# Attention in a graph and expert kernel: negated maximum in one instruction, softmax division in PSUM, probability sums placed anew

### Which function is being tuned?

```python
h = _layernorm(x, ln1_g, ln1_b)
q = (h @ wq + bq).reshape(B, S, N_HEADS, dk)
k = (h @ wk + bk).reshape(B, S, N_HEADS, dk)
v = (h @ wv + bv).reshape(B, S, N_HEADS, dk)
scores = jnp.einsum('bqhd,bkhd->bhqk', q, k) / np.sqrt(dk).astype(np.float32)
attn = jax.nn.softmax(scores, axis=-1)
ctx = jnp.einsum('bhqk,bkhd->bqhd', attn, v).reshape(B, S, D)
x = x + ctx @ wo + bo
```

### What does the change do?

The negation is folded into the reduction and the buffer nm goes. The reciprocal is written back to bank 7 and the division reads it there, so the buffer rden goes too. SUM_KT shrinks from 12 to 11 key tiles and PE_KT grows from 4 to 5. VectorE keeps its sums only in the last unit; in the others GpSimd does all 10 additions (it did 9, VectorE 2). RING_STEPS are new, and the first row sum of a unit waits for the divide of the one before.

```diff
--- before.py
+++ after.py
@@ -134,13 +134,11 @@
 
         WG16 = scratch[:, 2048:2048 + KT * (WA + WB)].bitcast(F16).rearrange("p (s k n) -> p s k n", s=2, k=KT)
         wsl16 = scratch[:, 3584:3584 + KT * P].bitcast(F16).rearrange("p (s k n) -> p s k n", s=2, k=KT)
-        rden = scratch[:, 2048:2560]
         p_sum = scratch[:, 0:2048]
         qk32 = scratch[:, 4608:5632].rearrange("p (b n) -> p b n", b=2)
         yT = scratch[:, 2048:2048 + KT * CAP].rearrange("p (k n) -> p k n", k=KT)
         gt = sb("gt", [P, PAIR, 8])
         mx = sb("mx", [P, 16, 2, 2])
-        nm = sb("nm", [P, 16])
         nm16 = sb("nm16", [P, 16], F16)
         small = gv[:, :, :, :].rearrange("p a b c -> p (a b c)")
 
@@ -273,9 +271,8 @@
         UNITS = (HEADS // 4) * (N // QC)
 
 
-        SUM_KT = (0, 1, 2, 3, 4, 6, 8, 9, 10, 12, 13, 14)
-        PE_KT = (5, 7, 11, 15)
-        DVE_SUMS = (5, 10)
+        SUM_KT = (0, 1, 2, 3, 5, 6, 8, 9, 11, 12, 14)
+        PE_KT = (4, 7, 10, 13, 15)
         SUM_OPS = len(SUM_KT) - 1
         STEPS = 4 * T
         PAIRS = 32
@@ -287,8 +284,8 @@
 
 
 
-        RING_STEPS = (0, 2, 3, 4, 5, 6, 7, 8, 9, 13, 14, 16, 17, 20, 22, 24, 26, 29, 29, 32, 34, 34, 37, 37,
-                      41, 41, 45, 45, 48, 49, 50, 53, 53, 57, 57, 62)
+        RING_STEPS = (0, 1, 2, 4, 5, 7, 10, 11, 15, 16, 19, 19, 21, 25, 26, 28, 29, 31, 33, 34, 34, 36, 37, 39,
+                      41, 42, 44, 46, 47, 47, 49, 50, 52, 54, 55, 59)
         assert len(RING_STEPS) == len(RING)
 
         def ring_at(n):
@@ -567,8 +564,6 @@
 
             for u in range(UNITS - 1):
                 for i in range(1, len(SUM_KT)):
-                    if i in DVE_SUMS:
-                        continue
                     if i == 1 and u > 0:
                         pool.wait_ge(den_done, u)
                     elif i > 1:
@@ -814,7 +809,7 @@
                 if kt == 0 and u > 0:
                     pe.wait_ge(ctx_saved, u)
                 if kt == PE_KT[0] and u > 0:
-                    pe.wait_ge(sums_inverted, 4 * u)
+                    pe.wait_ge(ctx_kept, u)
                 for h in range(4):
                     ins = mm(B[6][h * DK:(h + 1) * DK, :], V[:, kt, (4 * g + h) * DK:(4 * g + h + 1) * DK],
                              PT[:, kt % PTK, h * QC:(h + 1) * QC], start=(kt == 0), stop=(kt == T - 1))
@@ -1414,25 +1409,23 @@
                     h = i // 8
                     hs = slice(4 * h, 4 * h + 4)
                     dve.wait_ge(max_read, m + 1)
-                    link(v.tensor_reduce(nm[:, hs], mx[:, hs, :, :].rearrange("p n a b -> p n (a b)"), AX.X, ALU.max))
                     if u > 0:
                         dve.wait_ge(max_turned, 4 * (u - 1) + h + 1)
-                    v.tensor_scalar(nm16[:, hs], nm[:, hs], -1.0, None, ALU.mult).then_inc(negmax, 1)
+                    v.tensor_reduce(nm16[:, hs], mx[:, hs, :, :].rearrange("p n a b -> p n (a b)"), AX.X, ALU.max,
+                                    negate=True).then_inc(negmax, 1)
 
             def invert_sums(u, q):
 
                 dve.wait_ge(den_done, u + 1)
-                if u > 0 and q == 0:
-                    dve.wait_ge(ctx_kept, u)
                 part = slice(q * P, (q + 1) * P)
-                v.reciprocal(rden[:, part], B[7][:, part]).then_inc(sums_inverted, 1)
+                v.reciprocal(B[7][:, part], B[7][:, part]).then_inc(sums_inverted, 1)
 
             def divide_ctx(u):
                 g, c = u // NC, u % NC
                 dve.wait_ge(sums_inverted, 4 * (u + 1))
                 dve.wait_ge(ctx_saved, u + 1)
                 part = xT[:, g, c * QC:(c + 1) * QC]
-                v.tensor_tensor(part, part, rden, ALU.mult).then_inc(ctx_kept, 1)
+                v.tensor_tensor(part, B[7], part, ALU.mult).then_inc(ctx_kept, 1)
 
             def sum_probs(u, i):
 
@@ -1533,10 +1526,10 @@
                         invert_sums(u - 1, DIVIDE_STEPS.index(n))
                     if n == DIVIDE_STEPS[-1] and u > 0:
                         divide_ctx(u - 1)
-                    for i in range(1, len(SUM_KT)) if u == UNITS - 1 else DVE_SUMS:
-                        if n == 4 * SUM_KT[i] + 5:
-                            sum_probs(u, i)
                     if u == UNITS - 1:
+                        for i in range(1, len(SUM_KT)):
+                            if n == 4 * SUM_KT[i] + 5:
+                                sum_probs(u, i)
                         for stage, first in ((sum_x2, STATS_STEP), (norm_x2, NORM_STEP), (rank, TOP_STEP), (give_slots, SLOT_STEP)):
                             if stage_of(n, first) is not None:
                                 stage(stage_of(n, first))
@@ -1546,7 +1539,7 @@
                 dve.wait_ge(sums_inverted, 4 * (UNITS - 1) + q + 1)
                 dve.wait_ge(ctx_saved, UNITS)
                 part = xT[:, g, c * QC + q * P:c * QC + (q + 1) * P]
-                v.tensor_tensor(part, part, rden[:, q * P:(q + 1) * P], ALU.mult).then_inc(last_ctx_kept, 1)
+                v.tensor_tensor(part, B[7][:, q * P:(q + 1) * P], part, ALU.mult).then_inc(last_ctx_kept, 1)
 
             sum_x2(CHUNKS - 1)
             norm_x2(CHUNKS - 1)
```

### What does the profiler show before the change?

How to read it: one execution, slowest core, us unless ns; L and a number is a source line. 1 busy time by engine, 2 the same in 40 slices (tenths; PEclk the granted TensorE clock), 3 DMA queues, 4 the chain that set the end, 5 groups by cost and what they waited for, 6 DMA issues and landing times.

```text
span 1071.3 us, 15075 instructions
## 1 busy us (share of the span) xinstructions
PE 906.3 (85%) x5504; PEld 444.7 (42%) x5504; DVE 849.0 (79%) x1308; ACT 597.0 (56%) x1056; POOL 540.2 (50%) x316
## 2 busy tenths in 40 slices
PE   2989888887879799898998989898978763899995
PEld 1768777776544222222222222222233232555553
DVE  5769999999668888889798988989768683676762
ACT  1456555565424566565766656566654442666762
POOL 2035555553223476566686666676656824511212
PEclk9989999999989899898999999999998685999998
DMA  7713228000042200000000200000000024556400
GB/s 279 209 32 127 80 83 249 2 2 2 18 101 59 59 1 1 1 1 1 2 1 1 79 1 1 1 1 1 1 1 1 35 103 153 198 200 213 145 25 30
DMA packets 53053, 66.84 MB, mean 62 GB/s; under 512 B 17548, under 2 KB 45671, under 8 KB 50932
## 3 DMA queue, kind: packets, MB, share of 16 engines
q1 hardware_dynamic: 50036, 60.10, 17.9%
q0 software_dynamic: 2944, 5.77, 1.5%
HBM read 44.94 MB, written 16.39 MB: 57 GB/s over the span
## 4 chain that ended last, share of the span: by engine, by line
PE 46%; DVE 36%; issue 9%; ACT 3%; POOL 3%; DMA 2%; SPq 1%; POOLq 0%; DVEq 0%; ACTq 0%
DVE mx L1411 10%; PE wide L787 7%; PE B L819 7%; PE B L803 7%; PE B L975 6%; PE wide L961 5%; DVE scratch L1290 4%; DVE scratch L1296 3%; DVE T L1435 2%; PE B L808 2%; DVE scratch L1302 2%; PE B L749 2%; DVE scratch L1428 2%; PE B L727 2%; DVE nm L1420 1%
## 5 line engine op out<-in xcount | busy, mean ns | idle before, releaser
L1156 ACT ACTIVATE R<-B 128x512 f32<-128x512 f32 x512 | 288.3, 596 | 197.0 <-PE B L803 190.6
L1411 DVE TENSOR_REDUCE mx<-wide 128x2 f32<-128x1024 f32 x256 | 300.7, 1213 | 65.8 <-PE wide L787 64.9
L577 POOL TENSOR_TENSOR scratch<-scratch,R 128x2048 f32<-128x2048 f32 x56 | 253.9, 4534 | 110.7 <-ACT R L1156 69.4
L803 PE MATMUL B<-R 97*128 97x512 f16 x512 | 187.5, 401 | 12.2 <-ACT R L1156 9.2
L787 PE MATMUL wide<-R 96*128 96x512 f16 x512 | 152.0, 393 | 30.9 <-DVE mx L1411 23.6
L819 PE MATMUL B<-R 128*32 128x512 f32 x1024 | 144.2, 638 | 0.0
L803 PEld LDWEIGHTS B<-R 97*128 97x128 f16 x512 | 45.2, 99 | 200.6 <-ACT R L1156 129.2
L727 PE MATMUL B<-R,scratch 128*128 128x257 f16 x768 | 127.6, 275 | 0.0
L513 POOL TENSOR_TENSOR scratch<-R,neg_sr 128x512 f32<-128x512 f32 x64 | 72.6, 1140 | 88.8 <-DVE scratch L1302 60.6
L724 PE MATMUL B<-R,scratch 128*128 128x258 f16 x256 | 70.5, 275 | 35.2 <-DVE scratch L1302 26.3
L626 POOL DMA_INDIRECT out_dram<-R x32 | 30.6, 957 | 111.6 <-DVE R L1577 104.3
(11 more groups left out here) (163 smaller groups left out, 1364.7 us busy)
## 6 DMA issues: line engine op xcount, KB each, us to landing
R<-in_adj_dram SPq DMA_DIRECT2D x8, 2048.0 KB, 9.5
R<-in_L_ffn_w_dram SPq DMA_DIRECT2D x16, 1024.0 KB, 7.1
R<-R SPq DMA_DIRECT2D x36, 128.0 KB, 2.3
moe_x<-blank SPq DMA_DIRECT2D x1, 3212.5 KB
moe_in<-blank SPq DMA_DIRECT2D x1, 3200.0 KB
R<-moe_x SPq DMA_DIRECT2D x8, 385.5 KB
T<-moe_in SPq DMA_DIRECT2D x8, 384.0 KB
XI<-in_x_dram SPq DMA_DIRECT2D x4, 512.0 KB, 6.2
```

The costliest lines, as they stand in the source:

```text
L577: nc.gpsimd.tensor_tensor(p_sum, PT[:, SUM_KT[0] % PTK, :] if i == 1 else p_sum, PT[:, SUM_KT[i] % PTK, :], ALU.add).then_inc(p_summed, 1)
L803: mm(B[4 + m % 2], k_stack[0:HROWS + 1, 4 * g + h, kt * P:(kt + 1) * P], q_stack[0:HROWS + 1, 4 * g + h, c * QC:(c + 1) * QC], start=True, ...
L1156: A(PT[:, kt % PTK, h * QC:(h + 1) * QC], B[4 + m % 2], ACT.Exp, scale=SCALE).then_inc(p_made, 1)
L1411: v.tensor_reduce(mx[:, i // 2, i % 2, :], wide[k % 2][:, :].rearrange("p (a n) -> p a n", a=2), AX.X, ALU.max).then_inc(max_read, 1)
```

### What were the times without the change?

| | before |
|---|---|
| median of 3 runs | 1069.96 us (1069.09 to 1073.99) |
| span of the profiled execution | 1071.3 us |
| PE busy (matmuls) | 906.3 us, 85% |
| DVE busy | 849.0 us, 79% |
| ACT busy | 597.0 us, 56% |
| POOL busy | 540.2 us, 50% |
| chain that ended last | PE 46%, DVE 36%, issue 9% |

### What did the forecast say?

No engine was full: TensorE and VectorE alternated, VectorE's long pieces holding TensorE back. Seven units at 5 us gave 35, the last unit's add about 2 and first maxima search about 1: 1069.96 - 38 gives 1032 us, range 1018 to 1052.

### What happened to the run time?

Run time went up by 5.1%.

| | before | after |
|---|---|---|
| median | 1070.28 us (1069.09 to 1073.99, 4 runs) | 1126.59 us (1125.22 to 1129.15, 4 runs) |
| after / before | | 1.0514, 95% interval 1.0495 to 1.0532 |
| span of the profiled execution | 1071.3 us | 1123.5 us |
| PE busy | 906.3 us, 85% | 922.6 us, 82% |
| DVE busy | 849.0 us, 79% | 772.3 us, 69% |

The change made the kernel 56 us slower. VectorE does 77 us less work and its share of the chain fell from 36% to 24%, so the relief that was counted on arrived. The time went up all the same.

The account below looks back on a forecast made before the run.

Parts of the forecast that it names:

- VectorE loses about 12 us of work a unit: In each of seven units, VectorE sheds two sums 4.6 us, four negations 3.8, divide 3.5; about 40 us busy remain.
- The long pieces of VectorE are what TensorE pauses for, and without them seven units give 35 us: Divide, negation and two probability sums delay maxima and TensorE; units fall from about 60 to 55 us, 7 x 5 = 35.
- 2.2 us for the clock: In a unit's 55.35 us of TensorE work, 4% lost clock, about 2.2 us, expected to go without the pauses.
- TensorE is then the limit, with 54.0 us of work and about 1 us of pauses: Per unit after the change: 55.35 - 2.2 + 0.86 = 54.0 us TensorE work, about 1 us pauses, 55 us in all.
- One row sum more for 0.86 us and a tenth GpSimd addition that fits: Added per unit: 0.86 us on TensorE; ten GpSimd adds take 45.3 us, fitting any unit above 50 us.
- The milder rival: Late tenth GpSimd add and four probability buffers stall ScalarE 3 us a unit, 1053 us; no chance of its own given.
- The last unit gets about 2 us shorter by one VectorE addition less: In the last unit, one VectorE add fewer saves about 2 us.
- The rival that was named, the new sums and positions only add and the time ends at 1077 us: TensorE's 55 us are already the unit's true length; additions cost 8 x 0.86 = 7 us, nothing gained; slower had chance 0.04.

### Why was the prediction wrong?

The prediction was 1032 us, faster, with 1018 to 1052 us as its range; the kernel takes 1126.6 us, against 1070.3 before. **The main cause is the new list of positions of the maxima in the order of work: with the old list put back alone the kernel took 1075.4 us, 51 us less.** The second is the wait of the first row sum for the divide, which lies too late: with the divide's steps alone moved ahead it took 1100.3 us, 26 us less. With both it took 1047.9 us. The prediction priced neither.

- **VectorE loses about 12 us of work a unit: nearly right.** Busy time per unit fell from 53.7 to 42.8 us, by 10.9. The divide with an operand in PSUM was estimated at 0.7 us and took 0.69 (4.26 before); the negation's 0.95 us went.
- **The long pieces of VectorE are what TensorE pauses for, and without them seven units give 35 us: right for the instructions.** With only the three instruction changes made, the kernel took 1036.6 us, 35 us less than before; a unit fell from 61.4 to 55.8 us (means of six) and TensorE's waits for maxima to nothing. The prediction had 60 to 55 us; it took a window of 60 us with 55.35 us of work of TensorE for a unit, where a whole unit held 56.2. Of these 5.7 us, 3.2 are waits of TensorE; the other 2.4 are the same matmuls done in less time, the granted clock being 1.00 in place of 0.94 to 1.00. The prediction had reckoned with 2.2 us for the clock.
- **TensorE is then the limit, with 54.0 us of work and about 1 us of pauses: this step failed.** The sum of work was near: 57.9 us busy in the kernel after, 56.3 with the early divide, 54.7 with the old positions too. But the pauses were taken as what a relieved VectorE leaves over. They are set by the order of the lists. In the kernel after, TensorE idles 10.1 us a unit, of it 3.0 for exponentials, 2.2 for the placing of rows, 2.6 for the divide and 1.8 for maxima. Even with both causes undone 2.5 us of pauses stay. The step read which engine is loaded and didn't lay the new positions beside the waits that each of them carries.
- **What in the positions costs.** Two things are shown, in part. First, the bank of a transposed row is used again by the second entry behind it, which waits until ScalarE has copied the row; ScalarE does so two steps behind the transpose. The old list leaves 3, 2 and 2 steps between the row and that entry, the new one 2, 2 and 2. In the new list two of the rows share their step with a weighing, and TensorE waits 1.08 us behind each of them, against 0.42 and 0.65 us behind the old list's two rows with the same distance. With the copy moved one step ahead, on top of the early divide, the kernel fell from 1100.3 to 1081.8 us. Second, in the new list eleven of the 36 entries stand at a step with a weighing, the multiplication of a key tile's probabilities by V (about 1.0 us), against two in the old one, and leave stretches of steps that have nothing but a score of 0.2 to 0.4 us and then wait for an exponential of 0.60 us. With those eleven moved to a neighbouring step the wait for exponentials fell from 3.0 to 1.0 us a unit, but new waits for maxima of 2.8 us came, three of the six units ran at a granted clock of 0.92 to 0.97, and only 7.6 us were won (1100.3 to 1092.7 us). Part of that is the first finding over again, as two rows were moved away from the weighing with it. The old list has pairs of entries midway between two weighings; that the pairs are what makes it good was argued from the rows, not tried. Even added up, 18.5 and 7.6 us don't reach the 52 us between the kernels with the new and the old list (1100.3 and 1047.9 us); how the rest is shared stays open.
- **The wait for the divide was in the diff, and was not priced.** The change moves the first row sum from key tile 5 to 4, from step 27 to 23, and makes it wait for the divide instead of the last reciprocal, while VectorE's divide stands at step 23 itself, behind a maximum of step 21 and a reciprocal. TensorE stood still for 2.6 us a unit and the matmuls behind it were slower: 4.2 us of a unit in all (68.0 to 63.8 us with the divide early), 1.6 times the wait in view. Right behind it, for 4.1 us, the granted clock was 0.58.
- **One row sum more for 0.86 us and a tenth GpSimd addition that fits: right.** The row sum took 1.0 us a unit, and no engine waits for GpSimd in the unit (45.2 us busy of 68). The milder rival, that the tenth addition comes late and stalls ScalarE, did not come about: all of ScalarE's idle time there, 29.6 us, was ended by TensorE's scores. But that part of the change earns nothing: the kernel with only the instructions changed (1036.6 us) is 11 us faster than the one that has the moved sums as well, with the old positions and the early divide (1047.9 us). A run with the sums alone was not made; those two kernels also differ in the steps of the divide.
- **The last unit gets about 2 us shorter by one VectorE addition less: wrong.** It took 81.4 us before and 85.9 after. In all six traces with the moved sums it took 85.1 to 86.3 us, in the two with the old sums 81.1 and 81.4. These 4 us go with the moved sums and not with the positions or the steps of the divide; why was not looked into.
- **The rival that was named, the new sums and positions only add and the time ends at 1077 us, had the right sign and not the reason.** It priced the row sums at 7 us, gave the instructions nothing and the positions nothing beyond that. The positions and the divide cost more than the instructions gain. From kernel to kernel the steps are -35 us (instructions alone), +11 (moved sums, with the early divide) and +79 (new positions and late divide). They lead from the kernel before to the kernel after, so their sum of +55 has to meet the +56 measured; each step depends on what was changed ahead of it.

### What carries over to other kernels?

Where engines work through fixed lists and wait for each other in order, a new interleaving is a change in its own right: for each moved entry write down which semaphore it waits for, who raises it, and how many steps lie between. A busy share tells how much work there is, not whether a list lets it flow; TensorE was at 92% of a unit before, at 85% after, with nearly the same work. And a consumer that is moved ahead (here by four steps) needs its producer moved ahead too: look at what stands before that producer in its own queue.

### What did the runs show of the hardware?

- A multiplication of two SBUF operands, 128x512 in float32, took 4.25 us while GpSimd was adding, from 496.82 to 501.07 us, and it ended just behind GpSimd's two additions (491.37 + 9.16 = 500.53 us). The one in the last unit, with GpSimd idle, took 0.69 us. The lines of VectorE and GpSimd in the kernel before:

```profile
496.82 4.25 DVE L1435 TENSOR_TENSOR T<-T,scratch 128x512 f32<-128x512 f32 x1
```

```profile
491.37 9.16 POOL L577 TENSOR_TENSOR scratch<-scratch,R 128x2048 f32<-128x2048 f32 x2
```

```profile
811.87 0.69 DVE L1435 TENSOR_TENSOR T<-T,scratch 128x512 f32<-128x512 f32 x1
```

With one operand in PSUM it took 0.69 us beside the same GpSimd additions, in all six units that have them. The Trainium skill (GPSIMD Engine Reference, Specifications) says that GpSimd's SBUF interface is shared with VectorE and contended by VectorE instructions with two SBUF inputs. These traces agree, 4.25 us against 0.69. How the 35 us of the changed instructions divide between the multiplication and the negation was not tried.
- The Trainium skill (VectorE: DVE Perf Modes, The TRN2 errata) gives 691 ns for a float32 addition of two tensors of 512 elements. These traces agree for a multiplication: 694 ns with both operands in SBUF and GpSimd idle, 691 to 692 ns with one of them in PSUM.
- A pause of TensorE of 2.6 us was followed by slower matmuls. Eight weighing matmuls took 1.77 us behind it and 1.00 us elsewhere. The granted clock was 1.00 in the 7.4 us up to the end of the pause and 0.58 in the 4.1 us behind it, so TensorE ran there at the lower of its two levels (1.2 GHz) for most of the time, and then at the upper one (2.4 GHz) again.
- Such a pause alone doesn't decide it. With the old positions and the late divide, one unit ran at 1.00 and took 59.4 us, the next at 0.97 and took 61.1 us, with the same waits in both, one of them of 2.9 us. And with the eleven entries moved, where no single wait of TensorE is longer than 1.0 us, one unit ran at 0.92 and took 65.9 us, another at 1.00 and took 61.9 us, with 5.9 and 6.1 us of waits.
